# Building a graph's count matrix: source marks made one batch ahead, degrees summed with the counts streamed, unread products removed

## The chip, the cores and the metric

The kernel runs on one core of one Trainium2 chip. The metric is the device time of one execution in microseconds (us). Engines are named as the profile names them: PE is TensorE's matmul, PEld its weight load, DVE is VectorE, ACT is ScalarE, POOL is GpSimd, SP is SyncE, which issues most of the DMAs.

## The reference, cut

Four graph layers follow each other on 1250 nodes of 1024 features, each with a residual and a layer norm. All use the same 21250 edges. The kernel first builds two dense matrices from the edge lists, and only that stage is touched by the change:

```python
W = jnp.zeros((OUTDIM, INDIM)).at[row, col].add(nnz_weight)     # layer 0: a sparse weight matrix
x = _layernorm(x + (x @ W.T + bias))
...
deg = jax.ops.segment_sum(jnp.ones_like(dst), dst, num_segments=n)   # layers 2 and 3
out = jax.ops.segment_sum(h[src] * norm[:, None], dst, num_segments=n)
```

The segment sums of layers 2 and 3 become products with a 1280x1280 matrix of edge counts, `counts_t`, and the degree of a node is the sum of its column over all sources.

## The kernel before, in words

The program is a row of stages with a barrier of all engines between them: `setup` (0 to 14 us), `build_graph` (20.6 to 137.7 us), `front_stage` (137.7 to some 310 us: layer 0 and the projections of layer 1), `attention_stage` and `layers_stage`. Every semaphore and every instruction's place on its engine is written out by hand, so an engine's order is the order of the code.

`build_graph` goes over the nodes in `BATCHES` = 29 batches of 44 nodes (4 cells of 11). For a batch the edges that end in its nodes lie in 8 tiles of 128 edges. Batch b needs four steps:

- DVE marks (`make_hot`, L349): a one-hot matrix of each edge's source within its block, `src_hot` 128x1024, and one of each edge's key, `key_hot` 128x880. There are two buffers of each.
- For the first `WEIGHT_BATCHES` = 24 batches ACT scales the source marks by the edge weights in 8 small steps (`weigh_hot`, L401).
- PE multiplies (`add_cells`, L438): 8 products into `count_ps`, and in the first 24 batches 8 more (16 records) into `weight_ps`. `counted` tells that the counts are there, `cells_done` that the weights are there too.
- DVE adds the sums into `weights_held` (`add_weights`, L369) and `counts_t` (`add_counts`, L362), both one batch late: in the iteration of batch b they add batch b-1.

SP stores each finished piece of `weights_held` (to `wt_d`) and each finished 128-row block of `counts_t` (to `counts_d`, 640 KB each), and loads the turned weights back into `w_lo`; ACT splits them into `w_hi` in between (L414). After every third batch or so PE sums the degrees of one block of 128 nodes (`add_degrees`, L465): 10 products with a block of `counts_t` as the stationary side and two columns of ones as the moving one. When all ten blocks are there, DVE copies the degrees (L384), ACT takes roots, DVE two reciprocals.

`fill` (L472) issues products of a constant whose result nobody reads: 8 after each batch from the 25th on, and 16 at the very end of PE's part.

The front stage starts with layer 0's first row tile: PE multiplies 48 times (three passes of 16, L770), the last pass needing `w_lo` as DVE rewrites it (L1032); DVE then reads the sum (L926), which also frees the only PSUM buffer for the second tile.

Of the kernel before, what the change touches and what calls it, by code (L numbers as in the profile page):

```python
# [17 lines left out]
F32, F32R, I32 = DT.float32, DT.float32r, DT.int32  # L18
# [234 lines left out]
def build_graph(nc, g, edge_fields, wt_d, w_hi, w_lo, xt_first, xt_d):  # L253
# [3 lines left out]

    COUNT_LAG, FILL = 1, 8
    whole_at = [min(-(-(j + 1) * P // (CELL * BATCH)), BATCHES) for j in range(BLOCKS)]
    weights_at = [-(-(k + 1) * P // (CELL * BATCH)) for k in range(KB)]  # L260
    high_at = [at + 3 for at in weights_at]
    rounds = nc.values_load(g["rounds"][0:1, 0:1], min_val=1, max_val=CELL_ROUNDS)
    with nc.Fori(0, rounds), ExitStack() as ctx:
# [9 lines left out]
        src_weight = [m.sb(f"src_weight{s}", [P, 2 * BATCH, P]) for s in range(2)]  # L273
        ones = m.sb("ones", [P, 2], F32R)
# [3 lines left out]
        degree_ps = m.ps("degree_ps", [P, BLOCKS, 2])  # L278
        next_landed, row_moved = m.sem("next_landed"), m.sem("row_moved")
# [4 lines left out]
            m.sem(n) for n in "src_ready key_ready weighted_ready counted cells_done added weight_out".split())  # L284
        degrees_summed, rooted, weight_stored, counts_stored = (
            m.sem(n) for n in "degrees_summed rooted weight_stored counts_stored".split())
        raw_ready = m.sems("raw_ready", KB)
# [41 lines left out]
        def _(dve):  # L329
# [16 lines left out]

            def make_hot(b):
                s, tiles = b % 2, slice(b * BATCH, (b + 1) * BATCH)
                for hot, held, width, ready in ((src_hot[s], edge_src, P, src_ready),  # L349
                                                (key_hot[s], edge_key, CELL_COLS, key_ready)):  # L350
                    if b >= 2 and hot is src_hot[s]:
                        dve.wait_ge(counted, b - 1)
                        dve.wait_ge(weighted_ready, min(b - 1, WEIGHT_BATCHES))
                    elif b >= 2:
                        dve.wait_ge(cells_done, b - 1)
                    wide = [P, 2 * BATCH, width]
                    nc.vector.tensor_tensor(
                        hot[:, :, :], g["iota"][:, 0:width].unsqueeze(1).to_broadcast(wide),
                        held[:, tiles, :].rearrange("p g t -> p (g t)").unsqueeze(2).to_broadcast(wide),
                        ALU.is_equal).then_inc(ready, 1)  # L360
# [24 lines left out]
            dve.drain()  # L385
# [41 lines left out]
        def _(pe):  # L427
# [36 lines left out]

            def add_degrees(j):  # L465
                pe.wait_ge(added, whole_at[j])
                for a in range(BLOCKS):
                    last = nc.tensor.matmul(degree_ps[:, j, :], g["counts_t"][:, a, j * P:(j + 1) * P], ones[:, :],
                                            start=(a == 0), stop=(a == BLOCKS - 1))
                last.then_inc(degrees_summed, 1)  # L470

            def fill(n):  # L472
                for _ in range(n):
                    nc.tensor.matmul(turn_ps[1][:, 0:PAIR], picked(g, 0, 2), picked(g, 0, 4), start=True, stop=True)

            pe.wait_ge(weight_kept, 1)
            for b in range(BATCHES + 1):
                if b < BATCHES:
                    add_cells(b)
                if WEIGHT_BATCHES <= b < BATCHES:  # L480
                    fill(FILL)
                for j in range(BLOCKS):
                    if whole_at[j] + COUNT_LAG + 1 == b:
                        add_degrees(j)
            for j in range(BLOCKS):
                if whole_at[j] + COUNT_LAG + 1 > BATCHES:
                    add_degrees(j)
# [1767 lines left out]
```

## Time and profile before

| | |
|---|---|
| time, median of 3 runs (lowest to highest) | 1523.38 us (1523.0 to 1527.24) |
| the profiled execution's own time | 1529.03 us |
| its span, first to last instruction | 1527.2 us |
| `build_graph` in it | 20.6 to 137.7 us |
| busy over the whole span: PE, DVE, ACT | 94%, 51%, 28% |
| 40 to 60 us: busy DVE, PE, ACT (of 20 us) | 18.89, 18.00, 14.87 us |
| 134 to 136 us: busy DVE, PE, ACT (of 2 us) | 0.07, 2.00, 0.00 us |

The whole program is PE's, but shares over the whole span say nothing on one stage: the last two lines are two places of the same stage. A row of the timeline reads: start, duration, engine, line, operation, output and inputs, shapes and count, and in square brackets how long the engine was idle before it and for whom it waited.

### The profile page before, as it was taken

The page shows a single profiled execution, that of the slowest core. Times are in us where ns is not written, and L with a number is a line of the kernel's source. Part 1 is how long each engine was busy: PE and PEld are TensorE (multiplying, and loading weights), DVE is VectorE, ACT ScalarE, POOL GpSimd, SP SyncE. Part 2 cuts the span into 40 slices and gives each one's busy share as a digit, 9 for nine tenths or more (in the row PEclk, how much of TensorE's full clock was granted, in tenths as well). Part 3 has the DMA queues.
Part 4 walks back from the last instruction along what each step waited for, and adds up shares of the span by engine and source line. Part 5 has one row for each costly group of instructions (what it writes and reads, how often), then busy time and mean ns, then how long its engine had stood idle before and what let it go on. Part 6 is the DMA issues. An engine that isn't in the chain of part 4 may idle for free.

```text
span 1527.2 us, 17966 instructions
## 1 busy us (share of the span) xinstructions
PE 1439.1 (94%) x6962; PEld 1157.2 (76%) x6962; DVE 780.9 (51%) x1339; ACT 424.5 (28%) x716; POOL 250.9 (16%) x305
## 2 busy tenths in 40 slices
PE   3998999949999999899999999999999999999995
PEld 3887888836666666688888888888888888888884
DVE  6996777527888888544436622401033232401343
ACT  7771422236666664212111100201200010201000
POOL 3000000047776672000000000000000100000000
PEclk9998999969999999999999999999999999999998
DMA  1666343456655751522126443230076543400352
GB/s 47 174 169 186 124 116 104 114 148 190 183 162 167 206 181 55 165 94 90 55 89 240 160 172 118 83 111 0 1 234 193 197 147 112 145 1 0 106 190 91
DMA packets 101796, 195.44 MB, mean 128 GB/s; under 512 B 26791, under 2 KB 61400, under 8 KB 101712
## 3 DMA queue, kind: packets, MB, share of 16 engines
q1 hardware_dynamic: 77434, 121.01, 26.3%
q0 software_dynamic: 22608, 73.09, 13.8%
q8 instruction: 55, 0.90, 0.3%
q10 hardware_dynamic: 1670, 0.21, 0.1%
q14 instruction: 29, 0.24, 0.0%
HBM read 140.33 MB, written 53.92 MB: 127 GB/s over the span
## 4 chain that ended last, share of the span: by engine, by line
PE 58%; DVE 0%; ACT 0%; issue 0%; POOL 0%; DVEq 0%
PE layers_y_ps L1823 36%; PE layers_y_ps L1844 17%; PE layers_up_ps L1791 2%; PE layers_turn_ps L1807 2%; PE layers_y_ps L1860 1%; PE layers_turn_ps L1779 0%; PE layers_y_ps L1868 0%; DVE layers_parts_lo L1991 0%; DVE layers_y L2024 0%; POOL out L1764 0%; ACT layers_parts_hi L1935 0%; DVE layers_y L574 0%; DVE layers_y L2086 0%; DVE layers_ln_stats L2090 0%; DVE layers_ln_stats L568 0%
## 5 line engine op out<-in xcount | busy, mean ns | idle before, releaser
L1844 PE MATMUL layers_y_ps<-layers_parts_hi,layers_counts 128*128 128x512 f32 x464 | 143.6, 391 | 0.0
L1844 PE MATMUL layers_y_ps<-layers_parts_lo,layers_counts 128*128 128x512 f32 x464 | 143.4, 390 | 0.0
L1253 POOL DMA_INDIRECT attention_got<-xl_d,attention_src x120 | 124.9, 1041 | 48.0 <-issue 33.5
L1823 PE MATMUL layers_y_ps<-layers_w_hi,layers_parts_hi 128*128 128x512 f32 x400 | 126.0, 396 | 0.0
L1823 PE MATMUL layers_y_ps<-layers_w_lo,layers_parts_hi 128*128 128x512 f32 x400 | 123.7, 390 | 0.0
L1823 PE MATMUL layers_y_ps<-layers_w_hi,layers_parts_lo 128*128 128x512 f32 x400 | 123.6, 390 | 0.0
L1844 PEld LDWEIGHTS layers_y_ps<-layers_parts_lo,layers_counts 128*128 128x128 f32 x464 | 87.1, 188 | 18.7
L1844 PEld LDWEIGHTS layers_y_ps<-layers_parts_hi,layers_counts 128*128 128x128 f32 x464 | 86.9, 188 | 18.9
L1253 POOL DMA_INDIRECT attention_got<-xl_d,heads_first_src x64 | 64.4, 1006 | 209.1 <-issue 202.9
L1316 PE MATMUL attention_mix_ps<-attention_weighted,attention_hot 128*110 128x260 f32 x368 | 95.3, 383 | 1.4 <-DVE attention_weighted L1470 1.4
L1283 PE MATMUL attention_row_ps<-attention_bent,edges_att_rows 128*128 128x512 f32 x184 | 94.8, 598 | 0.0
L1997 DVE SCALAR_TENSOR_TENSOR layers_parts_lo<-layers_y_ps,layers_parts_hi 128x1024 fp32r<-128x1024 f32 x16 | 19.6, 1225 | 146.8 <-ACT layers_parts_hi L1941 146.8
L1991 DVE TENSOR_TENSOR layers_parts_lo<-layers_turn_ps,layers_parts_hi 128x1024 fp32r<-128x1024 f32 x24 | 29.4, 1224 | 127.4 <-ACT layers_parts_hi L1935 127.4
L1935 ACT ACTIVATE layers_parts_hi<-layers_turn_ps 128x1024 fp32r<-128x1024 f32 x24 | 24.6, 1026 | 247.9 <-PE layers_turn_ps L1807 247.9
L1316 PEld LDWEIGHTS attention_mix_ps<-attention_weighted,attention_hot 128*110 128x110 f32 x368 | 62.6, 175 | 34.1 <-issue 18.1
L1823 PEld LDWEIGHTS layers_y_ps<-layers_w_lo,layers_parts_hi 128*128 128x128 f32 x400 | 75.1, 188 | 16.4
L1823 PEld LDWEIGHTS layers_y_ps<-layers_w_hi,layers_parts_lo 128*128 128x128 f32 x400 | 75.1, 188 | 16.1
L1823 PEld LDWEIGHTS layers_y_ps<-layers_w_hi,layers_parts_hi 128*128 128x128 f32 x400 | 73.3, 188 | 14.4
L1271 PEld LDWEIGHTS attention_message_ps<-all_ident,attention_got 128*128 128x128 f32 x368 | 46.2, 144 | 45.1 <-issue 37.1
L1271 PE MATMUL attention_message_ps<-all_ident,attention_got 128*128 128x128 f32 x368 | 57.4, 280 | 21.1 <-DMA attention_got<-xl_d,heads_first_src 19.8
L1823 PE MATMUL layers_y_ps<-fetched_w_hi,layers_parts_hi 128*128 128x512 f32 x240 | 76.1, 398 | 0.5 <-DVE layers_parts_lo L1991 0.5
L1823 PE MATMUL layers_y_ps<-fetched_w_lo,layers_parts_hi 128*128 128x512 f32 x240 | 75.5, 395 | 0.0
(317 smaller groups left out, 2803.1 us busy)
## 6 DMA issues: line engine op xcount, KB each, us to landing
layers_counts<-counts_d SPq DMA_DIRECT2D x30, 640.0 KB, 4.1
layers_rest<-x_d SPq DMA_DIRECT2D x23, 512.0 KB, 4.0
x_d<-layers_y POOLq DMA_DIRECT2D x20, 512.0 KB, 2.9
self_d<-layers_y POOLq DMA_DIRECT2D x20, 512.0 KB, 5.2
fetched_x<-x_d SPq DMA_DIRECT2D x17, 512.0 KB, 3.5
fetched_raw<-in_L_gnn_W_self POOLq DMA_DIRECT2D x16, 512.0 KB, 5.7
fetched_raw<-in_L_gnn_W_neigh POOLq DMA_DIRECT2D x16, 512.0 KB, 8.2
heads_dst_wide<-in_dst_held SPq DMA_DIRECT2D x13, 512.0 KB, 3.8
```

What stands on the lines that cost most here:

```text
L1253: pool.indirect_dma_start(held(j, a)[:, t, :], None, xl_d, bass.IndirectOffsetOnAxis(src[s][:, a * QUAD + t:a * QUAD + t + 1], 0))\
L1271: nc.tensor.matmul(message_ps[b][:, t * P:(t + 1) * P], held(j, a)[:, t, k * P:(k + 1) * P], g["ident"][:, :], is_transpose=True, start=(t ...
L1283: nc.tensor.matmul(row_ps[j % 2][:, :], g["att_rows"][:, k, (1 - a) * HEADS:(1 - a) * HEADS + P], bent[i % 3][:, :], start=(i % UNITS == 0 ...
L1316: last = nc.tensor.matmul(mix_ps[j % 2][0:2 * SUB, 0:HEADS * (HEAD_DIM + 1)], hot[j % 2][:, t:t + 2, :].rearrange("p t n -> p (t n)"), wei ...
L1791: last = nc.tensor.matmul(up_ps[:, a:a + HALF], rows_in[t % 2][:, k, :], w[k][:, a:a + HALF], start=(k == 0 and p == 0), stop=(k == KH - 1 ...
L1807: last = nc.tensor.transpose(turn_ps[:, k * P:(k + 1) * P], rows_in[:, k * P:(k + 1) * P], g["ident"][:, :])
L1823: last = nc.tensor.matmul(y_ps[n % 2][:, a:a + HALF], rows_in[t][:, k * P:(k + 1) * P], w[k][:, a:a + HALF], start=(k == 0 and p == 0), st ...
L1844: last = nc.tensor.matmul(y_ps[n % 2][:, a:a + HALF], counts[c % 2][:, k, :], part[k][:, a:a + HALF], start=(k == 0 and part is hi), stop= ...
L1860: last = nc.tensor.matmul(y_ps[n % 2][:, a:a + HALF], counts[c % 2][:, k, :], part[k][:, a:a + HALF], start=(k == 0 and part is hi), stop= ...
L1935: nc.scalar.activation(hi[t], turn_ps[:, :], ACT.Copy).then_inc(turned_high, 1)
L1991: nc.vector.tensor_tensor(lo[t], turn_ps[:, :], hi[t].bitcast(F32), ALU.subtract).then_inc(turned_low, 1)
L1997: nc.vector.scalar_tensor_tensor(out=lo[t], in0=y_ps[n % 2][:, :], scalar=scale, in1=hi[t].bitcast(F32), op0=ALU.mult, op1=ALU.subtract).t ...
```

## The change

The marks are split into `mark_keys(b)` and `mark_sources(b)`. The sources of batch 0 are marked ahead of the loop; iteration b then marks the keys of batch b and the sources of batch b+1, and only then adds weights and counts of batch b-1. The waits of each step stay what they were for the same batch.

The degree sums are made for pairs of blocks, five times instead of ten: the ones (now 128x128) are stationary and 256 columns of `counts_t` stream past. Every partition of the result then holds all 256 sums, so DVE picks each node's own with the identity (`take_degrees`: for each block one multiply-and-sum over 128x128 from PSUM), in four iterations of the loop and once after it. The copy of all degrees is gone. There are two result buffers, so from the third pair on PE waits until DVE has taken the pair two back. `fill` is gone.

```diff
-    COUNT_LAG, FILL = 1, 8
+    COUNT_LAG = 1
+    pair_at = whole_at[1::2]
...
+            def mark_sources(b):
+                if b >= 2:
+                    dve.wait_ge(counted, b - 1)
+                    dve.wait_ge(weighted_ready, min(b - 1, WEIGHT_BATCHES))
+                mark(src_hot[b % 2], edge_src, b, P, src_ready)
...
+            def take_degrees(pair):
+                dve.drain()
+                dve.wait_ge(degrees_summed, pair + 1)
+                for j in range(2):
+                    nc.vector.tensor_tensor_reduce(unread[:, j, :], degree_ps[:, pair % 2, j * P:(j + 1) * P],
+                                                   g["ident"][:, :], 1.0, 0.0, ALU.mult, ALU.add,
+                                                   g["degree"][:, 2 * pair + j:2 * pair + j + 1])\
+                        .then_inc(degrees_taken, 1)
...
+            mark_sources(0)
             for b in range(BATCHES):
-                make_hot(b)
+                mark_keys(b)
+                if b + 1 < BATCHES:
+                    mark_sources(b + 1)
                 if 1 <= b <= WEIGHT_BATCHES:
                     add_weights(b - 1)
                 if b >= COUNT_LAG:
                     add_counts(b - COUNT_LAG)
+                for pair in range(BLOCKS // 2):
+                    if pair_at[pair] + COUNT_LAG + 2 == b:
+                        take_degrees(pair)
...
-            dve.wait_ge(degrees_summed, BLOCKS)
-            nc.vector.tensor_copy(g["degree"][:, :], degree_ps[:, :, 0])
...
-                if WEIGHT_BATCHES <= b < BATCHES:
-                    fill(FILL)
...
-            fill(2 * FILL)
```

DVE in the steady part of the loop. `build_src_hot0` and `build_key_hot0` are the first buffers of the two marks, `build_weight_ps`/`build_count_ps` the sums. Before, two iterations:

```order
L357 TENSOR_TENSOR build_src_hot1<-edges_iota,build_edge_src 128x1024
L357 TENSOR_TENSOR build_key_hot1<-edges_iota,build_edge_key 128x880
L372 TENSOR_TENSOR held_weights_held<-build_weight_ps0,held_weights_held 110x512
L366 TENSOR_TENSOR held_counts_t<-build_count_ps0,held_counts_t 128x10x44
L357 TENSOR_TENSOR build_src_hot0<-edges_iota,build_edge_src 128x1024
L357 TENSOR_TENSOR build_key_hot0<-edges_iota,build_edge_key 128x880
```

Now:

```order
L351 TENSOR_TENSOR build_key_hot1<-edges_iota,build_edge_key 128x880
L351 TENSOR_TENSOR build_src_hot0<-edges_iota,build_edge_src 128x1024
L377 TENSOR_TENSOR held_weights_held<-build_weight_ps0,held_weights_held 110x512
L371 TENSOR_TENSOR held_counts_t<-build_count_ps0,held_counts_t 128x10x44
L351 TENSOR_TENSOR build_key_hot0<-edges_iota,build_edge_key 128x880
L351 TENSOR_TENSOR build_src_hot1<-edges_iota,build_edge_src 128x1024
```

The four steps of an iteration are the same; the source mark has moved from ahead of its own batch's key mark to ahead of the batch before's adds.

PE from the last batch with weights to the end of the stage. `build_turn_ps1` is what `fill` writes. Before:

```order
L457 MATMUL build_weight_ps1<-build_src_weight1,build_key_hot1 110x128 x8
L468 MATMUL build_degree_ps<-build_ones,held_counts_t 128x2 x10
L447 MATMUL build_count_ps0<-build_key_hot0,build_src_hot0 128x110 x8
L474 MATMUL build_turn_ps1<-edges_pick 128x256 x8
...
L474 MATMUL build_turn_ps1<-edges_pick 128x256 x8
L468 MATMUL build_degree_ps<-build_ones,held_counts_t 128x2 x20
L474 MATMUL build_turn_ps1<-edges_pick 128x256 x16
```

Now:

```order
L477 MATMUL build_weight_ps1<-build_src_weight1,build_key_hot1 110x128 x8
L467 MATMUL build_count_ps0<-build_key_hot0,build_src_hot0 128x110 x8
L467 MATMUL build_count_ps1<-build_key_hot1,build_src_hot1 128x110 x8
L467 MATMUL build_count_ps0<-build_key_hot0,build_src_hot0 128x110 x8
L490 MATMUL build_degree_ps<-held_counts_t,build_ones 128x256 x10
L467 MATMUL build_count_ps1<-build_key_hot1,build_src_hot1 128x110 x8
L467 MATMUL build_count_ps0<-build_key_hot0,build_src_hot0 128x110 x8
L490 MATMUL build_degree_ps<-held_counts_t,build_ones 128x256 x10
```

All 56 products of `fill` are gone, and one group of 10 degree products of 256 columns stands at the end where 20 of 2 columns and 16 fills stood.

DVE at the end of the stage, now (`ISA` rows: each multiply-and-sum and the read of its sum):

```order
L371 TENSOR_TENSOR held_counts_t<-build_count_ps0,held_counts_t 128x10x44
L383 ISA build_unread,all_degree<-build_degree_ps,all_ident 128x128
L383 ISA all_degree 128x1
L383 ISA build_unread,all_degree<-build_degree_ps,all_ident 128x128
L383 ISA all_degree 128x1
```

Ahead of the roots DVE now takes one pair of blocks where it copied 128x10 degrees.

## Rows read from the trace of the kernel before

**Rows 1.** Timeline, steady loop, DVE: one iteration that waits, one that doesn't.
```profile
49.98 1.21 DVE L357 TENSOR_TENSOR build_src_hot<-edges_iota,build_edge_src 128x1024 fp32r<-128x1024 f32 x1
...
52.59 0.69 DVE L372 TENSOR_TENSOR held_weights_held<-build_weight_ps,held_weights_held 110x512 f32<-110x512 f32 x1 [0.41 <-PE build_weight_ps L457]
...
53.72 1.22 DVE L357 TENSOR_TENSOR build_src_hot<-edges_iota,build_edge_src 128x1024 fp32r<-128x1024 f32 x1
...
54.85 1.07 DVE L357 TENSOR_TENSOR build_key_hot<-edges_iota,build_edge_key 128x880 fp32r<-128x880 f32 x1
...
55.84 0.68 DVE L372 TENSOR_TENSOR held_weights_held<-build_weight_ps,held_weights_held 110x512 f32<-110x512 f32 x1
...
56.96 1.21 DVE L357 TENSOR_TENSOR build_src_hot<-edges_iota,build_edge_src 128x1024 fp32r<-128x1024 f32 x1
```

**Rows 2.** The same stretch on PE and ACT; then the wait's total, times, longest.
```profile
53.77 2.00 PE L457 MATMUL build_weight_ps<-build_src_weight,build_key_hot 128*110 128x128 f32 x16 [0.38 <-ACT build_src_weight L408]
...
54.97 2.45 ACT L408 ACTIVATE build_src_weight<-build_src_hot,build_edge_weight 128x128 f32<-128x128 f32 x8 [1.25 <-DVE build_src_hot L357]
...
56.02 1.07 PE L447 MATMUL build_count_ps<-build_key_hot,build_src_hot 128*128 128x110 f32 x8 [0.25 <-issue]
...
DVE held_weights_held L372 <- PE build_weight_ps L457: 8.6, 15, 3.3
```

**Rows 3.** Timeline, DVE: the loop's start, and the iterations of batches 25 and 26.
```profile
31.77 0.69 DVE L372 TENSOR_TENSOR held_weights_held<-build_weight_ps,held_weights_held 110x512 f32<-110x512 f32 x1 [3.29 <-PE build_weight_ps L457]
...
32.90 1.22 DVE L357 TENSOR_TENSOR build_src_hot<-edges_iota,build_edge_src 128x1024 fp32r<-128x1024 f32 x1
...
113.97 1.22 DVE L357 TENSOR_TENSOR build_src_hot<-edges_iota,build_edge_src 128x1024 fp32r<-128x1024 f32 x1
...
116.61 1.22 DVE L357 TENSOR_TENSOR build_src_hot<-edges_iota,build_edge_src 128x1024 fp32r<-128x1024 f32 x1
```

**Rows 4.** Timeline: the end of the stage and the first work of the next.
```profile
125.16 1.79 PE L447 MATMUL build_count_ps<-build_key_hot,build_src_hot 128*128 128x110 f32 x8
...
126.99 0.62 DVE L366 TENSOR_TENSOR held_counts_t<-build_count_ps,held_counts_t 128x440 fp32r<-128x440 f32 x1 [2.36 <-PE build_count_ps L447]
...
133.06 3.76 PE L474 MATMUL build_turn_ps<-edges_pick 128*128 128x256 f32 x16
133.24 0.17 DVE L384 COPY all_degree<-build_degree_ps 128x10 f32<-128x10 f32 x1 [5.63 <-PE build_degree_ps L468]
...
133.91 0.16 DVE L391 RECIPROCAL all_root<-all_root 128x10 f32<-128x10 f32 x1
...
137.72 1.06 ACT L837 ACTIVATE front_xt_hi<-dense_xt_first 128x1024 fp32r<-128x1024 f32 x1 [3.94 <-PEq L99]
```

**Rows 5.** The stores of the counts, from issue to landing (tile view, 100 to 150 us).
```profile
DMA to landing us min/median/max: 3.9/4.2/4.6
```

**Rows 6.** Groups of DVE instructions: shapes, count, busy us, mean ns, idle before.
```profile
L1433 DVE CUSTOM_DVE_ANT_0 attention_weighted<-attention_spread_ps,attention_far,heads_best 128x512 f32<-128x512 f32 x46 | 32.7, 749 | 18.1 <-PE attention_spread_ps L1293 18.1
...
L1433 DVE DVE_READ_ACCUMULATOR2_ANT attention_unit_max<- 128x1 f32 x92 | 7.6, 83 | 0.0
...
L2004 DVE TENSOR_TENSOR layers_counts<-layers_counts,all_ident 128x128 fp32r<-128x128 f32 x10 | 2.8, 284 | 0.0
```

**Rows 7.** Stretches: length, busy PE, PEld, DVE, ACT, POOL, granted clock, DMA share, GB/s.
```profile
134.00:136.00 2.00, 2.00 (x12) 2.00 (x11) 0.07 (x1) 0.00 (x0) 0.00 (x0) 0.50 0.00 0
...
154.00:156.00 2.00, 2.00 (x7) 1.53 (x6) 1.21 (x4) 0.54 (x2) 0.00 (x0) 0.57 0.62 248
156.00:158.00 2.00, 2.00 (x7) 1.57 (x6) 0.29 (x1) 1.93 (x6) 0.00 (x0) 0.58 0.91 285
```

**Rows 8.** Timeline, front stage: end of the first tile's products, its sum, second tile.
```profile
146.43 3.90 PE L770 MATMUL front_y_ps<-dense_w_lo,front_xt_hi 128*128 128x512 f32 x16
...
151.42 1.22 DVE L926 TENSOR_TENSOR front_y<-front_y_ps,front_x 128x1024 f32<-128x1024 f32 x1
...
152.79 5.51 PE L770 MATMUL front_y_ps<-dense_w_hi,front_xt_hi 128*128 128x512 f32 x16 [2.46 <-DVE front_y L926]
```

More of the change, by code:

```diff
@@ L273, in build_graph @@
         src_weight = [m.sb(f"src_weight{s}", [P, 2 * BATCH, P]) for s in range(2)]
-        ones = m.sb("ones", [P, 2], F32R)
+        ones = m.sb("ones", [P, P], F32R)
+        unread = m.sb("unread", [P, 2, P])
         count_ps = [m.ps(f"count_ps{s}", [P, BATCH * CELL_COLS]) for s in range(2)]
@@ L277, in build_graph @@
         turn_ps = [m.ps(f"turn_ps{s}", [P, HALF]) for s in range(2)]
-        degree_ps = m.ps("degree_ps", [P, BLOCKS, 2])
+        degree_ps = m.ps("degree_ps", [P, 2, PAIR])
         next_landed, row_moved = m.sem("next_landed"), m.sem("row_moved")
@@ L284, in build_graph @@
             m.sem(n) for n in "src_ready key_ready weighted_ready counted cells_done added weight_out".split())
-        degrees_summed, rooted, weight_stored, counts_stored = (
-            m.sem(n) for n in "degrees_summed rooted weight_stored counts_stored".split())
+        degrees_summed, degrees_taken, rooted, weight_stored, counts_stored = (
+            m.sem(n) for n in "degrees_summed degrees_taken rooted weight_stored counts_stored".split())
         raw_ready = m.sems("raw_ready", KB)
@@ L345, in _, with mark, mark_keys @@
             dve.drain()
[L347 to L360, printed above, removed]
+            def mark(hot, held, b, width, ready):
+                wide = [P, 2 * BATCH, width]
+                nc.vector.tensor_tensor(
+                    hot[:, :, :], g["iota"][:, 0:width].unsqueeze(1).to_broadcast(wide),
+                    held[:, b * BATCH:(b + 1) * BATCH, :].rearrange("p g t -> p (g t)").unsqueeze(2).to_broadcast(wide),
+                    ALU.is_equal).then_inc(ready, 1)
+            def mark_sources(b):
[3 more added lines that the diff above has]
+                mark(src_hot[b % 2], edge_src, b, P, src_ready)
+            def mark_keys(b):
+                if b >= 2:
+                    dve.wait_ge(cells_done, b - 1)
+                mark(key_hot[b % 2], edge_key, b, CELL_COLS, key_ready)
             def add_counts(b):
@@ L379, in _ @@
                     add_counts(b - COUNT_LAG)
+                for pair in range(BLOCKS // 2):
+                    if pair_at[pair] + COUNT_LAG + 2 == b:
+                        take_degrees(pair)
             for b in range(BATCHES - COUNT_LAG, BATCHES):
                 add_counts(b)
-            dve.wait_ge(degrees_summed, BLOCKS)
-            nc.vector.tensor_copy(g["degree"][:, :], degree_ps[:, :, 0])
+            for pair in range(BLOCKS // 2):
+                if pair_at[pair] + COUNT_LAG + 2 >= BATCHES:
+                    take_degrees(pair)
             dve.drain()
@@ L463, in add_cells, with add_degrees @@
                     pe.sem_inc(cells_done, 1)
-            def add_degrees(j):
-                pe.wait_ge(added, whole_at[j])
+            def add_degrees(pair):
+                pe.wait_ge(added, pair_at[pair])
+                if pair >= 2:
+                    pe.wait_ge(degrees_taken, 2 * (pair - 1))
                 for a in range(BLOCKS):
-                    last = nc.tensor.matmul(degree_ps[:, j, :], g["counts_t"][:, a, j * P:(j + 1) * P], ones[:, :],
+                    last = nc.tensor.matmul(degree_ps[:, pair % 2, :], ones[:, :],
+                                            g["counts_t"][:, a, pair * PAIR:(pair + 1) * PAIR],
                                             start=(a == 0), stop=(a == BLOCKS - 1))
                 last.then_inc(degrees_summed, 1)
-            def fill(n):
-                for _ in range(n):
-                    nc.tensor.matmul(turn_ps[1][:, 0:PAIR], picked(g, 0, 2), picked(g, 0, 4), start=True, stop=True)
             pe.wait_ge(weight_kept, 1)
@@ L479, in _ @@
                     add_cells(b)
-                if WEIGHT_BATCHES <= b < BATCHES:
-                    fill(FILL)
[L482 to L487, printed above, removed]
-            fill(2 * FILL)
+                for pair in range(BLOCKS // 2):
+                    if pair_at[pair] + COUNT_LAG + 1 == b:
+                        add_degrees(pair)
+            for pair in range(BLOCKS // 2):
+                if pair_at[pair] + COUNT_LAG + 1 > BATCHES:
+                    add_degrees(pair)
 def picked(g, first, end):
```

## The prediction

> **What bounds the kernel now.** I read the 2-us and 20-us stretches first, then the timeline of the graph stage engine by engine, then the waits. Nothing of the change lies outside that stage, and all engines meet at its end, so what counts is when the last of them arrives at the barrier, and in which state the front stage then starts.
>
> Inside the loop DVE is the bound, with a wait in two of three iterations. An iteration without a wait takes 53.72 to 56.96, 3.24 us; the one before it takes 49.98 to 53.72, 3.74 us, because the add of the weights waits for PE [rows 1]. The chain behind that wait runs in a ring: DVE marks the sources, ACT weighs them in 2.45 us and can't start sooner, PE's weight products wait for ACT and take 2.00 us, and DVE's add waits for PE [rows 2]. DVE waited 8.6 us in total there, 3.3 of them at the loop's start [rows 2, 3]. From the iteration of batch 2 (32.90) to that of batch 25 (113.97) 81.07 us pass for 23 iterations, 3.52 each [rows 3].
>
> At the end of the stage it is PE alone. The last counts are added by 127.61 (126.99 and 0.62). PE then works off degrees and fills up to 136.82 (133.06 and 3.76), while DVE is done at 134.07. The next stage's first work starts at 137.72, 0.9 us after PE's last product [rows 4].
>
> **The change part by part.**
>
> Sources ahead. Marked one iteration earlier, batch b's sources are ready before DVE's adds of iteration b-1, so ACT starts about 2.2 us into iteration b-1 and is done 4.7 us into it, 1.4 us into iteration b. PE's counts start when the keys are marked, 1.1 us into iteration b, and the weights follow at 2.1 and end at some 4.0, which is 0.8 us into iteration b+1 [rows 2]. The add that waits for them comes 2.1 us into iteration b+1 (55.84 against 53.72) [rows 1]. So 1.3 us of slack stand where a wait of 0.4 stood. The moved mark brings its own waits with it, for counts and weighing of batch b-1 when it marks batch b+1 in iteration b: both ended in iteration b-1 (at 2.2 and 1.4 us of it), and the mark comes 1.0 us into iteration b. Behind it on DVE stand the adds, which have the slack, and the next keys, whose wait (PE done with batch b-2) is that of an add before them. PE's degrees come after every sixth batch now, ten products that take 2.35 us at half clock (below) and half of that here, within the slack; PE's two steps need 3.07 us of 3.24 even without their overlap [rows 2]. ACT's split of a weight block in every third batch leaves it idle time too, since 1.25 us of idle stood ahead of its 2.45 [rows 2]. At the loop's start the third source mark goes into the 3.29 us wait and costs nothing, so 32.90 stays [rows 3]. Then 23 iterations take 23 x 3.24 = 74.5 us instead of 81.1: **-6.55 us**. The wider ones are one DVE step, bounded by 0.28 us for a 128x128 step, and left at nothing [rows 6].
>
> Taking the degrees. The multiply-and-sum of 128x128 isn't in the trace. The same kind of step on 128x512 took 0.749 us and the read of its sum 0.083; a plain step on 128x128 took 0.284 [rows 6]. A pair costs two of each: 2 x 0.284 = 0.57 at the least, 2 x 0.832 = 1.66 at the most. I take 2 x (0.284 + 0.083) = 0.73, nearest to the row with the same number of elements. Four pairs fall into the loop and lie fully on DVE's path: **+2.9 us** (2.3 to 6.6). The drain ahead of them is inside that range. PE's new wait, for the pair taken two back, is met many batches before.
>
> The last four batches. Before, 113.97 to 127.61 are 13.64 us [rows 3, 4]. Iterations without weights take 2.64 us (113.97 to 116.61) [rows 3]. Three of them are 7.9; then the last keys 1.07, the last counts at the half clock 1.79, and their add 0.62 [rows 1, 4], and 0.2 for the fourth pair's degree products, which at the half clock hold up one batch's counts. That is 11.6: **-2.0 us**. Without the fills I expect the granted clock to be at half here too, as the last counts of before were; only the last counts feel it.
>
> The end. From the last add before to PE's last product were 136.82 - 127.61 = 9.2 us [rows 4]. Now ten products of 256 columns follow; 16 fills of that size took 3.76 us at the half clock, so ten take 2.35 and their way out some 0.3. Then one pair is taken (0.73), and roots and reciprocals follow, 0.66 us (133.24 plus 0.17 to 134.07) [rows 4]. That is 4.05. The last store of the counts starts with the add and lands after 4.2 us, and SP waits for it [rows 5]; it was hidden under the fills and is now last by a hair. So 4.2: **-5.0 us**. The barrier's 0.9 us stay.
>
> The front stage. The fills ran at a granted 0.50 (1.2 of 2.4 GHz) [rows 7], and the front's products then at full clock: 16 in 3.90 us [rows 8]. Without them its first products start at half. The one stretch of the trace in which dense products begin before the clock is granted is 154 to 158 us: 3.4 us at half (0.57 and 0.58 in 2 us each), a loss of 1.7 us [rows 7]. DVE covers part of that: it is busy with its own chain until 151.42, when PE had been done since 150.33, 1.1 us of cover [rows 8]. A loss of 1.7 to 3.4 us thus delays the first sum by 0.6 to 2.3. Against it stands the second dip itself: it came after PE had idled 2.46 us for that sum [rows 8]. If PE finishes later, that gap shrinks towards 1.4 us and the dip may stay away, which gives 1.7 back. I take **+0.3 us** (-1.7 to +2.3).
>
> The Trainium skill has a rule that speaks against dropping the fills: in "TensorE: Matmul & The Clock Gate", section "Part 1: The HAM clock gate", the throttled clock is the default and activity releases it. By that rule alone the front's start would pay the whole 1.7 us and get nothing back, and the sum would be 1.4 us higher; the rows agree on the loss but show cover for 1.1 of it.
>
> Sum: -6.55 + 2.9 - 2.0 - 5.0 + 0.3 = -10.35 us. The profiled execution took 1529.0, so its like would take 1518.7; it lies 5.7 us above the median of the runs shown, and I subtract from the median: 1523.4 - 10.4 = **1513.0 us**, 0.7% less.
>
> **The rivals.**
>
> The wait only moves: something in the ring (ACT held by a late weight load, PE by its degrees, DVE's own source mark) keeps the iteration at 3.52 us. Then only the end and the last batches gain: 1513.0 + 6.5 = 1519.5. For it: DVE and PE are both nearly full, and ACT's split waits for a load whose landing gets closer. Against it: each had a computed slack above 1 us. Chance 0.12.
>
> Costly takes: each pair at 1.66 us, +0.93 five times: 1517.6. For it: it is a custom DVE step, and with 512 columns it is dearer than a plain one. Chance 0.08.
>
> A cold front: the half clock lasts twice the 3.4 us of the row and the second dip stays: a loss of 3.4, less 1.1 of cover, is +2.3 instead of +0.3, and 1515; with a second such loss in a later gap 1516. For it: the dip at 154 followed a gap. Against it: DVE's cover. Chance 0.13. This rival is what the Trainium skill's rule above would do here.
>
> Slower: the clock stays at half far into the front stage. Each us at half costs 0.5 there, as long as PE is the bound. With 10.6 us gained ahead of the front and 1.1 of cover, 23 us at half eat the whole gain, and 33 us make it slower by 0.3%: 1528 and more. For it: before the barrier PE was busy and still at 0.50 [rows 7]. Against it: those were degrees of two columns and fills, while the front's 16 large products at 152.79 were back at full after 3.4 us. Chance 0.04.
>
> That the change doesn't do what it says is excluded by the orders shown.
>
> **How the numbers follow.** The forecast has 0.63, with 1510 to 1516 as its own range. About 0.3% (4.6 us) is what a measurement of this kernel can tell from no change, so faster means below 1518.8. Forecast, costly takes and cold front lie below it, 0.84 together, less 0.02 for both of the latter at once; most of the first rival lies within 0.3%, and with that 0.14; slower has 0.04. The range reaches from 1508.5 (cheap takes, the dip gone, a slightly shorter loop) to 1519.5, which takes in the takes' upper bound and the middle of the first rival.
>
> **What would show it.** In the changed kernel's timeline: iterations of 3.2 to 3.3 us with no wait of the add of weights on PE (3.5 would be the first rival); the source mark with no idle time before it; pairs of multiply-and-sums of about 0.35 us each; the last add of counts near 122 us, the front's first ACT step near 127; the granted clock at 0.50 at the front's first products and back at 1.00 after 3 to 7 us. A front stage whose own length grows by more than 3 us, or a loop still at 3.5, would make the prediction wrong.

## The result, and the profile after

The changed kernel takes 1519.51 us in the median of 7 executions (1518.78 to 1521.63), and 1519.48 in a second series of 9 (1518.01 to 1520.45). The ratio to the kernel before is 0.996 with a 95% interval of 0.9943 to 0.9977 in the first series, 0.9955 (0.9939 to 0.9971) in the second. So it is faster, by 0.4%; 1513.0 was forecast, with a range up to 1519.5. The kernel before took 1527.24 us in the median of the 7 executions of the first series (1523.0 to 1529.76, the three runs shown ahead among them) and 1523.88 in the second. The profiled execution of the changed kernel took 1519.35 us, that of the kernel before 1529.03: 9.68 us between the two traces, but only 3.4 between the changed kernel's median and that of the faster half of the executions of the kernel before (1522.93 for 41 of 80, below). That difference is what the experiments had to explain.

The timeline of the changed kernel (start and duration in us, engine, line, operation, in brackets the idle time before it and for whom), first DVE in the steady loop with one take of a pair, then the end of the stage and the start of the next:

```profile
46.98 1.22 DVE L351 TENSOR_TENSOR build_src_hot<-edges_iota,build_edge_src 128x1024 fp32r<-128x1024 f32 x1
48.11 0.68 DVE L377 TENSOR_TENSOR held_weights_held<-build_weight_ps,held_weights_held 110x512 f32<-110x512 f32 x1
...
50.22 1.21 DVE L351 TENSOR_TENSOR build_src_hot<-edges_iota,build_edge_src 128x1024 fp32r<-128x1024 f32 x1
...
55.72 1.06 DVE L351 TENSOR_TENSOR build_key_hot<-edges_iota,build_edge_key 128x880 fp32r<-128x880 f32 x1
...
59.18 0.29 DVE L383 CUSTOM_DVE_ANT_0 build_unread<-build_degree_ps,all_ident 128x128 f32<-128x128 f32 x1
59.39 0.08 DVE L383 DVE_READ_ACCUMULATOR2_ANT all_degree<- 128x1 f32 x1
...
59.60 1.07 DVE L351 TENSOR_TENSOR build_key_hot<-edges_iota,build_edge_key 128x880 fp32r<-128x880 f32 x1
...
118.06 0.29 DVE L383 CUSTOM_DVE_ANT_0 build_unread<-build_degree_ps,all_ident 128x128 f32<-128x128 f32 x1 [0.54 <-PE build_degree_ps L490]
...
119.92 1.92 PE L467 MATMUL build_count_ps<-build_key_hot,build_src_hot 128*128 128x110 f32 x8 [0.30 <-PE build_count_ps L467]
...
121.88 0.62 DVE L371 TENSOR_TENSOR held_counts_t<-build_count_ps,held_counts_t 128x440 fp32r<-128x440 f32 x1 [1.61 <-PE build_count_ps L467]
...
122.55 2.50 PE L490 MATMUL build_degree_ps<-held_counts_t,build_ones 128*128 128x256 f32 x10 [0.71 <-DVE held_counts_t L371]
...
126.12 0.16 DVE L411 RECIPROCAL all_root<-all_root 128x10 f32<-128x10 f32 x1
...
127.55 1.06 ACT L853 ACTIVATE front_xt_hi<-dense_xt_first 128x1024 fp32r<-128x1024 f32 x1 [1.56 <-PEq L99]
...
128.66 6.35 PE L786 MATMUL front_y_ps<-dense_w_hi,front_xt_hi 128*128 128x512 f32 x16 [3.60 <-ACT front_xt_hi L853]
...
142.60 1.23 DVE L942 TENSOR_TENSOR front_y<-front_y_ps,front_x 128x1024 f32<-128x1024 f32 x1 [1.39 <-PE front_y_ps L786]
...
143.97 3.99 PE L786 MATMUL front_y_ps<-dense_w_hi,front_xt_hi 128*128 128x512 f32 x16 [1.48 <-DVE front_y L942]
```

The loop is as the prediction drew it. The add of the weights has no idle time before it, and an iteration is 3.24 us (46.98 to 50.22) where it was 3.24 or 3.74 [rows 1]. The one with a take is 0.64 longer (55.72 to 59.60, 3.88). The last counts are added by 122.50, the front stage begins at 127.55, 10.17 us earlier than at 137.72 [rows 4]. There its first 16 products take 6.35 us.

The waits of DVE for PE's sums of the batches and pairs in the changed kernel (in all, times, longest, in us):

```profile
DVE build_unread L383 <- PE build_degree_ps L490: 3.1, 2, 2.6
DVE held_weights_held L377 <- PE build_weight_ps L477: 2.0, 1, 2.0
DVE held_counts_t L371 <- PE build_count_ps L467: 1.6, 1, 1.6
```

Of the 8.6 us in 15 waits for the weights [rows 2] one wait at the loop's start is left. Two of the five takes waited: the fourth 0.54 us, the last, behind the loop, 2.60.

The granted clock of the changed kernel by stretches (length, then busy PE, PEld, DVE, ACT, POOL, then the clock as a share of 2.4 GHz, DMA share and GB/s):

```profile
104.00:108.00 4.00, 3.42 (x29) 3.28 (x30) 4.00 (x6) 1.09 (x3) 0.00 (x0) 1.00 0.78 223
108.00:112.00 4.00, 1.83 (x12) 1.73 (x11) 4.00 (x6) 0.44 (x1) 0.00 (x0) 0.75 0.46 122
112.00:116.00 4.00, 2.98 (x13) 2.69 (x14) 4.00 (x6) 0.17 (x1) 0.00 (x0) 0.50 0.77 231
...
130.00:132.00 2.00, 2.00 (x6) 1.52 (x6) 2.00 (x2) 0.66 (x1) 0.00 (x0) 0.50 0.98 389
132.00:134.00 2.00, 2.00 (x7) 1.56 (x6) 2.00 (x3) 0.40 (x1) 0.00 (x0) 0.54 0.79 248
134.00:136.00 2.00, 2.00 (x10) 1.60 (x9) 2.00 (x3) 0.00 (x0) 0.00 (x0) 1.00 1.03 334
```

In the stretch in which the clock fell from 2.4 to 1.2 GHz (108 to 112 us, in the batches without weights) PE was busy for 1.83 of 4 us. The clock came back when the front's products had run for some 5 us.

### The profile page after: what moved, and what is told of

It is laid out like the page before. It is cut to its first block, busy times and chain, and to the rows that moved or that the text cites. A ratio compares the mean times of both kernels' runs of the same rounds, so it can differ in the third digit from the quotient of the medians.

```text
span 1517.6 us, 17781 instructions
## 1 busy us (share of the span) xinstructions
PE 1426.1 (94%) x6856; PEld 1145.3 (75%) x6856; DVE 782.0 (52%) x1358; ACT 424.4 (28%) x716; POOL 250.1 (16%) x305
## 4 chain that ended last, share of the span: by engine, by line
PE 58%; DVE 0%; ACT 0%; issue 0%; POOL 0%; DVEq 0%
PE layers_y_ps L1839 36%; PE layers_y_ps L1860 18%; PE layers_up_ps L1807 2%; PE layers_turn_ps L1823 2%; PE layers_y_ps L1876 1%; PE layers_turn_ps L1795 0%; PE layers_y_ps L1884 0%; DVE layers_parts_lo L2007 0%; DVE layers_y L2040 0%; POOL out L1780 0%; ACT layers_parts_hi L1951 0%; DVE layers_y L590 0%; DVE layers_y L2102 0%; DVE layers_ln_stats L584 0%; DVE layers_ln_stats L2106 0%
```

## The experiments

Each kernel's time is its own median. The ratios are against the executions of the kernel before in the same series, whose median was 1524.18 (31 executions), 1527.73 (30) and 1523.88 (19); the first experiment shows why these differ. A fill's result is never read, so no run leaves out a part of the computation.

**The same kernel again.** No edit.

> The kernel before once more, unchanged. Theory: its executions fall into two groups, near 1523 and near 1528.5 us, within one series on one chip; the prediction subtracted from a median of three in which two were of the low group, while the changed kernel's time belongs beside the high one. Then this copy shows times of both groups again, and its graph stage lasts the same 117 us in either; the difference lies in a later stage. Rival: the groups are chips, and all executions here lie in one group.

1524.64 us (1522.62 to 1535.4), ratio 1.0009 (0.9982 to 1.0036). Its ten executions span 12.8 us and those of the kernel before beside it 10.9 (1521.79 to 1532.64). The profiled execution took 1523.71. Its timeline, the places of [rows 4], and its stretches:

```profile
114.11 1.21 DVE L357 TENSOR_TENSOR build_src_hot<-edges_iota,build_edge_src 128x1024 fp32r<-128x1024 f32 x1
...
125.61 0.61 DVE L366 TENSOR_TENSOR held_counts_t<-build_count_ps,held_counts_t 128x440 fp32r<-128x440 f32 x1 [0.85 <-PE build_count_ps L447]
...
126.75 2.29 PE L468 MATMUL build_degree_ps<-build_ones,held_counts_t 128*128 128x2 f32 x20
128.90 2.14 PE L474 MATMUL build_turn_ps<-edges_pick 128*128 128x256 f32 x16
...
131.94 1.06 ACT L837 ACTIVATE front_xt_hi<-dense_xt_first 128x1024 fp32r<-128x1024 f32 x1 [2.32 <-PEq L99]
```

```profile
120.00:124.00 4.00, 3.70 (x32) 3.51 (x31) 4.00 (x5) 2.34 (x2) 0.00 (x0) 1.00 0.19 56
124.00:128.00 4.00, 3.85 (x35) 3.75 (x34) 1.38 (x3) 0.00 (x0) 0.00 (x0) 1.00 0.56 157
128.00:132.00 4.00, 3.04 (x26) 2.84 (x25) 0.63 (x4) 0.37 (x2) 0.02 (x1) 1.00 0.44 124
```

The same stretches of the trace that I had predicted from:

```profile
120.00:124.00 4.00, 3.72 (x29) 3.65 (x30) 4.00 (x5) 2.34 (x2) 0.00 (x0) 0.94 0.22 61
124.00:128.00 4.00, 3.85 (x19) 3.71 (x19) 1.24 (x3) 0.00 (x0) 0.00 (x0) 0.50 0.39 110
128.00:132.00 4.00, 4.00 (x22) 4.00 (x20) 0.00 (x0) 0.00 (x0) 0.00 (x0) 0.50 0.59 164
```

The same program, and in one execution the clock fell at about 123.5 us, in the other it stood at 1.00 to the stage's end. There the 16 fills take 2.14 us and not 3.76, 20 degree products 2.29, and the front stage begins 5.78 us earlier (131.94 against 137.72); the two executions' times differ by 5.32. The expectation that the difference would lie in a later stage was wrong: it lies in the last 14 us of the graph stage. Over the three series the 80 executions of the kernel before fall into groups: 41 at 1520.87 to 1525.13 us with a mean granted clock of 0.984 to 0.988, 29 at 1526.48 to 1531.15 with 0.981 to 0.983, 10 at 1531.95 to 1535.52 with 0.975 to 0.978. The trace of 1529.03 us has 0.981, that of 1523.71 has 0.986. For the third group there is no trace.

**Marks ahead alone**, and **streamed degrees alone** (old order of marks); the fills stay in both. The marks' edit is that of the change:

```diff
+            mark_sources(0)
             for b in range(BATCHES):
-                make_hot(b)
+                mark_keys(b)
+                if b + 1 < BATCHES:
+                    mark_sources(b + 1)
```

> The kernel before with the source marks made one batch ahead and nothing else; degrees and fills as before. Theory: iterations with weights go from 3.52 to 3.24 us, 23 of them, and the end of the stage is untouched: -6.5 us, with the front stage starting at full clock as before. Rival (the wait only moves): iterations stay at 3.5 us, 0 us.

> The kernel before with the degrees streamed in pairs and taken by DVE, marks in the old order, all fills kept. Theory: four takes of 0.64 us lie in the loop, +2.6 at most, part of it in DVE's waits on PE; at the end ten products of 256 columns replace twenty of 2 columns, -2: between -1 and +1 us. Rival: the takes are free in DVE's waits, and the loop does not grow, -2 us.

Marks ahead alone: 1516.24 us (1513.91 to 1521.82), ratio 0.9951 (0.9934 to 0.9968). That is 3.3 us less than the whole change. The front stage begins at 125.42, 6.52 us earlier than in the same kernel again. That this is the forecast's term of the loop, -6.55, is in part chance: the loop gave 6.48; the last four batches, with one source mark fewer in them, gave 1.13; and the end gave 1.15 back, because the clock fell in its 16 fills (3.31 us for 2.14). It was back when the front's products began:

```profile
121.22 3.31 PE L480 MATMUL build_turn_ps<-edges_pick 128*128 128x256 f32 x16
...
126.53 4.02 PE L776 MATMUL front_y_ps<-dense_w_hi,front_xt_hi 128*128 128x512 f32 x16 [2.00 <-ACT front_xt_hi L843]
```

Streamed alone: 1525.55 us (1524.25 to 1529.08), ratio 1.0008 (0.9993 to 1.0023): nothing gained.

**Without fills alone** (old order, old degrees), and **without fills but with the marks ahead** (old degrees):

```diff
-                if WEIGHT_BATCHES <= b < BATCHES:
-                    fill(FILL)
...
-            fill(2 * FILL)
```

> The kernel before without the unread products and nothing else. Theory: the last counts no longer wait behind 8 fills (-1), 8 and 16 fills behind them go, and the end is PE's 20 degree products and the roots: the stage ends near 131.8 instead of 136.8, -5 us; the front stage starts at half clock and its first sum comes 1.3 us later, of which about 1.1 is given back at the third tile: -4.8 in all. Rival (cold front): the front stage grows by more than 3 us, -2 or less.

> The changed kernel with the degrees as before (ten groups of two-column products, one copy at the end); marks ahead and no unread products. Theory: the four takes (0.64 us each in the changed kernel's loop) go, -2.6; at the end twenty products at half clock take 4.4 us instead of 2.5 and the take of 0.6, so the stage ends about 0.9 later than the last store: 1.5 to 2 us faster than the changed kernel, near 1517.5. Rival (PE without slack): the ten-fold degree products now delay the weights, iterations grow to 3.4, and it is no faster than the changed kernel.

Alone: 1525.27 us (1523.81 to 1527.17), ratio 1.0006 (0.999 to 1.0022). Its profiled execution took 1524.71. Against the trace of 1529.03 that is nearly the expected gain, against the executions that keep the clock it is a small loss. With the marks ahead: 1518.33 (1516.75 to 1520.96), ratio 0.9947 (0.9924 to 0.997), in the median 2.1 more than with the fills. The timeline of its profiled execution (1519.84):

```profile
120.24 0.62 DVE L369 TENSOR_TENSOR held_counts_t<-build_count_ps,held_counts_t 128x440 fp32r<-128x440 f32 x1 [1.61 <-PE build_count_ps L453]
...
120.35 4.40 PE L474 MATMUL build_degree_ps<-build_ones,held_counts_t 128*128 128x2 f32 x20
...
126.51 1.06 ACT L836 ACTIVATE front_xt_hi<-dense_xt_first 128x1024 fp32r<-128x1024 f32 x1 [1.19 <-PEq L99]
127.62 5.86 PE L769 MATMUL front_y_ps<-dense_w_hi,front_xt_hi 128*128 128x512 f32 x16 [2.87 <-ACT front_xt_hi L836]
```

The 16 fills at the end are gone, but 20 degree products take 4.40 us at 1.2 GHz instead of 2.29, and the front's first 16 products 5.86 where marks ahead with fills had 4.02. What the fills took, the clock takes back in this trace.

**The change with all its fills back**:

```diff
+                if WEIGHT_BATCHES <= b < BATCHES:
+                    fill(8)
...
+            fill(16)
```

> The changed kernel with all 56 unread products put back in the places they had. Theory (dropping them costs, once marks are ahead): the clock stays up in the last batches in most executions, the last counts take 1.07 instead of 1.92 us and the last ten degree products 1.3 instead of 2.5, the front stage starts at full clock; the 16 products at the end lie partly under the last store's landing: about 1 us faster than the changed kernel, near 1518.5, with some executions 3 to 5 us longer where the clock falls all the same. Rival (the prediction's sum, dropping them gains): the end grows by the 16 products and it lies near 1523.

1521.04 us (1518.0 to 1524.43), ratio 0.996 (0.9937 to 0.9983): 1.5 us more than without them, where 1 less was expected. Its profiled execution (1519.34, 1.7 below the median) held the clock in the last batches (last add done at 121.13, degrees in 1.33 us). But the last store of the counts, issued at 121.2, landed 4.9 us later, and after 3.34 us of idle PE the front's first 16 products took 6.75 us all the same.

With these four kernels the degrees and the fills form a table, marks ahead in all of them (the change took 1519.51 and 1519.48 in two series):

| median, us | old degrees | streamed degrees |
|---|---|---|
| with the 56 fills | 1516.24 | 1521.04 |
| without | 1518.33 | 1519.5 |

In these medians streaming costs 4.8 us with the fills and 1.2 without; dropping the fills costs 2.1 with the old degrees and gives 1.5 back with the streamed ones. They come from different series, though, in which the kernel before itself lay 3.5 us apart, and the executions of each kernel spread over 2.9 to 7.9 us. The ratios against the kernel before in the same series are 0.9951 and 0.996 with the fills, 0.9947 and 0.996 without. So streaming looks dearer either way, and what the 56 fills are worth isn't shown.

**Fills that hold the clock.** First the kernel before with 11 fills per batch instead of 8 (`FILL = 11`, 16 at the end as before); then the change with 8 fills in the last batches only (the first two added lines of the diff above); then marks ahead with the old degrees and 11 fills after batches 25 to 28, the ninth block's degrees moved ahead of the last add.

> The kernel before with 11 unread products after each late batch instead of 8, all else as before. Theory (the two groups of times of the kernel before are the clock falling or not falling in its last batches): with more of them the clock stays at 1.00 to the stage's end in nearly every execution, the upper group (1527 and above, 12 of 31) goes and the median lies at the lower group's, 1523. Rival (the groups come from elsewhere): two groups in the same proportion.

> The changed kernel with 8 unread products after each of batches 25 to 29 and none at the end. Theory (the clock falls in the last batches because TensorE waits for VectorE there, and costs about 0.85 us in the last counts, which took 1.92 us at half clock; the store of the last degrees then lands before or with VectorE's chain): the last counts take about 1.1 us, the front stage begins about 0.9 us earlier than in the changed kernel, 1518.6 us. Rival (the landing of the last store sets the end by itself and nothing of the 0.9 arrives): 1519.5. Since nothing is done by TensorE between the degrees and the front stage, both expect the front stage's first products at the half clock.

> Marks ahead, degrees as before, but the ninth block's products right after the last counts instead of behind the last add, 11 unread products after batches 25 to 28, none after batch 29, 16 at the end. Theory: loop at 3.24 us, no takes, clock up to the end, PE done about when the last store lands, 1.5 us earlier than with the marks alone (1516.2): 1514.5, and no upper group. Rival: the twenty degree products bring the clock down and the 16 behind them run at half, 1516 to 1517.

Eleven fills: 1525.99 us (1523.33 to 1527.5), ratio 0.999 (0.9966 to 1.0015); 1523 was expected, so the median missed. All ten executions lie at or below 1527.5; of the 30 of the kernel before beside it, 18 lay above. So the times above that come from these batches and go with the clock in them. But six of the ten still lie at 1525.93 to 1527.5, and the trace is of one of them (1525.93): the clock held to about 130 us, then the end's fills took 3.00 and the front's products started at half.

Eight fills in the change: 1520.25 (1518.73 to 1522.27), ratio 0.9972 (0.9957 to 0.9986); the theory's 1518.6 was missed. The trace (1521.65, 1.4 above the median) has the clock at 0.61 on the mean from 112 to 116 us and 0.54 from 116 to 120:

```profile
114.99 2.04 PE L497 MATMUL build_turn_ps<-edges_pick 128*128 128x256 f32 x8
...
122.52 0.62 DVE L371 TENSOR_TENSOR held_counts_t<-build_count_ps,held_counts_t 128x440 fp32r<-128x440 f32 x1 [1.28 <-PE build_count_ps L467]
...
128.73 1.06 ACT L859 ACTIVATE front_xt_hi<-dense_xt_first 128x1024 fp32r<-128x1024 f32 x1 [2.82 <-PEq L99]
```

At half clock 8 fills take 2.04 us and hold up the products behind them: the last add is 0.64 later than in the changed kernel. The front stage is 1.18 later, since the last store also landed after 4.5 us instead of 3.9. Up to its end's 16 fills the change with all its fills back issues the same products, and in its trace the clock stood at 1.00 from 112 to 124. So with 8 fills the clock falls in one execution and not in another.

Marks ahead with 11: 1516.87 (1514.03 to 1519.05), ratio 0.9928 (0.9907 to 0.9949); expected 1514.5, which only the fastest execution reached. Its rival (1516 to 1517) came true: in the trace (1518.67, 1.8 above the median) the clock fell at about 120 us in the 20 degree products of two columns, and the 16 fills behind them ran at half, with PE busy throughout:

```profile
118.60 3.00 PE L474 MATMUL build_degree_ps<-build_ones,held_counts_t 128*128 128x2 f32 x20
...
121.47 3.76 PE L480 MATMUL build_turn_ps<-edges_pick 128*128 128x256 f32 x16
```

**The end of the stage.** The last kernel without its 16 last fills; then marks ahead with the old degrees for blocks 0 to 7, the last pair alone streamed, fills of 11, 11, 11 and 4 after batches 25 to 28, and 18 behind the last degrees. The core of the second:

```diff
-            nc.vector.tensor_copy(g["degree"][:, :], degree_ps[:, :, 0])
+            nc.vector.tensor_copy(g["degree"][:, 0:BLOCKS - 2], degree_ps[:, 0:BLOCKS - 2, 0])
...
+            for a in range(BLOCKS):
+                last = nc.tensor.matmul(last_ps[:, :], ones[:, :], g["counts_t"][:, a, ROWS - PAIR:ROWS],
+                                        start=(a == 0), stop=(a == BLOCKS - 1))
+            last.then_inc(degrees_summed, 1)
+            fill(18)
```

> The changed kernel again, unaltered, as the measure for the other three beside it. Expected 1519.5 us, and a front stage whose first transpose begins near 127.5 us of the span, with its first 16 products at the half clock (about 6.3 us).

> Marks ahead of the adds, the old degrees on TensorE, fillers in batches 25 to 28, none at the end (the run e8_best without its 16 last ones). Theory (the last fills are on the path where the degrees end on TensorE: in e8_best they took 3.76 us between the last degrees and the copy, while the store's landing takes about 4): the front stage begins about 2 us earlier than e8_best's 126.1, 1515.0 us. Rival (without them the front stage starts at the half clock and gives 1.4 us back, its first 16 products 6.3 instead of 5.4): 1516.5.

> Marks ahead; blocks 0 to 7's degrees on TensorE as in the kernel before, the last pair's in streamed form; fillers after batches 25 to 28, and 18 at the end, under the landing of the last store. Theory (the marks' order alone earns the gain; takes cost 0.64 us each, of which one is left; fills under the last landing cost nothing and keep the clock at 1.00): the front stage begins near 123.3 us, its first 16 products take under 4.5 us, 1514.0 us. Rival (the old degrees' two-column products bring the clock down whatever follows): front start near 125, first products over 5.4, 1516.

Beside the change again (1519.48; its front stage began at 127.69 and its first 16 products took 6.33 us, as expected), no fills at the end gave 1515.92 us (1515.45 to 1516.66), ratio 0.9936 (0.9912 to 0.996), and the mixed kernel 1514.39 (1512.99 to 1516.83), ratio 0.9927 (0.9902 to 0.9951), the lowest median of all, 5.1 below the change; it isn't separated from the former by their ranges. The first lies between its two expectations: the front stage began at 125.39 and not at 124.1. It didn't wait for the degrees: PE was done with them at 122.18 and DVE at 123.06, but the last store of the counts, issued at 119.6, landed 4.7 us later, at 124.3. The second came out as expected. Its timeline, and the landing of its last store, issued at 117.9:

```profile
117.29 0.62 DVE L371 TENSOR_TENSOR held_counts_t<-build_count_ps,held_counts_t 128x440 fp32r<-128x440 f32 x1 [0.74 <-PE build_count_ps L460]
...
117.96 1.44 PE L500 MATMUL build_last_ps<-held_counts_t,build_ones 128*128 128x256 f32 x10 [0.71 <-DVE held_counts_t L371]
119.24 2.31 PE L487 MATMUL build_turn_ps<-edges_pick 128*128 128x256 f32 x18
...
120.45 0.16 DVE L404 RECIPROCAL all_root<-all_root 128x10 f32<-128x10 f32 x1
...
123.46 1.06 ACT L852 ACTIVATE front_xt_hi<-dense_xt_first 128x1024 fp32r<-128x1024 f32 x1 [3.13 <-PEq L99]
124.56 4.01 PE L785 MATMUL front_y_ps<-dense_w_hi,front_xt_hi 128*128 128x512 f32 x16 [3.02 <-ACT front_xt_hi L852]
```

```profile
DMA to landing us min/median/max: 4.4/4.4/4.4
```

DVE is done at 120.61 and PE at 121.55, yet the front stage begins at 123.46, 5.55 after the last add. The store landed at 122.3, behind both, so the store sets this end, and the 18 fills under it cost nothing in this trace.

## Why the prediction was wrong

**The base, the failed step.** The sum was made against the profiled execution, as its text says, and then taken from the median of the three runs shown, which lay 5.7 us lower. What failed there are two of its terms, "the end" (-5.0) and "the last four batches" (-2.0). For the trace the sum was nearly right: 1529.0 - 10.35 = 1518.7 was forecast for its like, and the changed kernel's trace took 1519.35. But the 5.7 us weren't noise around the same stage. The trace I read was of an execution whose clock had fallen at 123.5 us, and the two terms counted as gains what two of the three runs shown, by their times of 1523.0 and 1523.38, had never lost. The trace of the same kernel again allows the same sum against an execution that kept the clock (us; the loop from the mark of batch 2's sources to that of batch 25's, 33.05 to 114.11 in the new trace; in the changed kernel from the keys of the same batches, without the takes, which have a line of their own):

| | forecast | change against the trace of 1529.03 | against that of 1523.71 |
|---|---|---|---|
| up to the loop | 0 | +0.13 | -0.02 |
| loop | -6.55 | -6.50 | -6.49 |
| takes | +2.9 | +2.56 | +2.56 |
| last four batches | -2.0 | -1.30 | +0.23 |
| end | -5.0 | -5.06 | -0.67 |
| start of the front stage | -10.65 | -10.17 | -4.39 |
| front stage and behind | +0.3 | +0.49 | +0.03 |
| sum | -10.35 | -9.68 | -4.36 |

So of the 6.36 us that the last batches and the end gave against the first trace (7.0 were forecast), 5.92 exist only where the clock had fallen. In the trace of 1523.71 PE was done at 131.04, and the last store, issued at 126.3, had landed 3.9 us later, at 130.2. PE outlasted the store by only 0.8 us there, so the end had little more than that to give. From the trace alone it could have been asked: the 16 fills ran at 0.50 [rows 7] though PE was busy without a break, and the median lay 5.7 us below the profiled execution, near the 5.78 that the stage's end turned out to lose by it. Nor was the median firm: with more or fewer executions in the upper groups it came to 1523.38, 1527.24, 1524.18, 1527.73 and 1523.88 us.

**The loop** was right, in mechanism and size: 23 iterations in 74.57 us against 74.5 forecast, no wait on PE. The rival that the wait only moves falls, although its time, 1519.5, is what was measured; a time alone would have chosen the wrong story.

**The takes** were right: 0.64 us a pair for 0.73, with 0.29 us for the multiply-and-sum of 128x128, near the plain step's 0.284 [rows 6]. Costly takes fall.

**The last four batches** were 0.7 too short in the forecast, 11.6 for 12.34: the last counts began 0.36 us behind their keys, which the sum left out, and took 1.92 us for 1.79; and the iteration of the fourth take, which waited 0.54 us for degrees at half clock, grew by 0.4 beyond the take itself, where 0.2 was forecast.

**The end** was right for the trace read. From the last add to the front stage 5.05 us passed, 4.2 and 0.9 were forecast. DVE's chain ended at 126.28, the last store, issued at 122.5, landed at 126.4 (3.9 us), last by a hair as forecast; with the 0.9 us of the barrier that is 127.3, and 0.25 of the 127.55 is left unexplained.

**The front stage** came to +0.49 for +0.3, by the prediction's own steps. Its start lost: the first 16 products took 6.35 us for 4.02, and from its first ACT step to the first sum 15.05 us passed instead of 13.70 [rows 4, 8]. So of 2.33 us lost, 0.98 were covered and 1.35 arrived, where 1.7 to 3.4, 1.1 and 0.6 to 2.3 were forecast. That the price fits is luck. It was read from 154 to 158 us as a start in the half clock, but the products of 152.79 began at full clock, and it fell under way. The first 16 products in the trace of the kernel before, and its stretch ahead of those in [rows 7]:

```profile
138.83 4.02 PE L770 MATMUL front_y_ps<-dense_w_hi,front_xt_hi 128*128 128x512 f32 x16 [2.00 <-ACT front_xt_hi L837]
```

```profile
152.00:154.00 2.00, 1.21 (x5) 1.05 (x6) 1.91 (x3) 0.00 (x0) 0.00 (x0) 1.00 0.61 140
```

By the rule from the Trainium skill in the prediction ("TensorE: Matmul & The Clock Gate", "Part 1: The HAM clock gate") the loss stays; the trace agrees on the loss, but 0.86 us came back behind the first sum (9.68 against 8.82 earlier than before). There the gap ahead of the second tile's products had shrunk to 1.48 us, where the prediction had 1.4, and they ran without the dip of [rows 8], in 3.99 us for 5.51. So the cold front falls. That the shorter gap is the reason fits, but isn't shown: in all nine traces with a gap of 1.48 us these products took 3.98 or 3.99, while of the five with 2.45 or 2.46 three had the dip and two, marks ahead alone and streamed alone, hadn't. In marks ahead alone the gap is 2.45 us and the dip absent, in the mixed kernel 2.46 and the dip there:

```profile
140.49 3.98 PE L776 MATMUL front_y_ps<-dense_w_hi,front_xt_hi 128*128 128x512 f32 x16 [2.45 <-DVE front_y L932]
```

```profile
138.53 5.52 PE L785 MATMUL front_y_ps<-dense_w_hi,front_xt_hi 128*128 128x512 f32 x16 [2.46 <-DVE front_y L941]
```

What decides on it behind the longer gap, and why the clock falls in some executions of a program and not in others, stays open.

## What to carry to other kernels

Ask first whether the profiled execution is like the median, and whether the median is firm: where executions fall into groups, find the stretch that makes them (here the granted clock at a stage's end) and make the sum against each group, since savings in a stretch that half of the executions never lose are worth nothing to them. Unread products are to be judged by what stands beside them: 18 under the landing of a store cost nothing, while 8 in a batch whose clock had fallen took 2.04 us for 1.19 and held up the work behind them. A change of three edits can be faster and still hide that one edit alone is better; here neither of the other two gained anything alone, the marks' order earned all of it, and the mixed kernel took 5.1 us less than the change.

## What the runs showed of the hardware

- Executions of one and the same program differed by 12.8 us in 1524, in groups that go with the mean granted clock; with 8 fills of 256 columns per batch the clock stood at 2.4 GHz in the last batches of one execution and fell in another, and with 11 none of ten executions lay above 1527.5 us.
- Being busy didn't keep the clock: in the kernel with 11 fills and the old degrees PE was busy 4.00 of 4 us from 120 to 124, with degree products of two columns and then fills, and the granted clock was 0.52, after 1.00 in the 4 us before. In marks ahead alone it fell under fills too (0.50 from 122 to 124 us, PE busy throughout) and rose while PE had nothing to do, between 124.53 and 126.53. The stretch of the first, then 124 to 126 us of the second:

```profile
120.00:124.00 4.00, 4.00 (x21) 4.00 (x21) 0.63 (x4) 0.30 (x1) 0.00 (x0) 0.52 0.58 164
```

```profile
124.00:126.00 2.00, 0.53 (x3) 0.23 (x2) 0.00 (x0) 0.58 (x1) 0.35 (x3) 0.70 0.00 0
```

- The last store of the counts (640 KB) landed 3.9 to 4.9 us after its issue, in one kernel and another.
- A multiply-and-sum over 128x128 from PSUM took 0.29 us and the read of its sum 0.08, a pair with its drain 0.64 of DVE's path.
